# Local attention: the order of TensorE's work within a step, and the place of ScalarE's value copy beside a table load

**Profiler page.** How to read it: one execution, slowest core, us unless ns; L and a number is a source line. 1 busy time by engine, 2 the same in 40 slices (tenths; PEclk the granted TensorE clock), 3 DMA queues, 4 the chain that set the end, 5 groups by cost and what they waited for, 6 DMA issues and landing times. The chain is left out here.

```text
span 4347.4 us, 128585 instructions
## 1 busy us (share of the span) xinstructions
PE 4061.2 (93%) x53847; PEld 2019.5 (46%) x53847; DVE 3351.6 (77%) x5020; ACT 2915.0 (67%) x7325; POOL 2390.7 (55%) x1684
## 2 busy tenths in 40 slices
PE   5998999999999999998979999999999999987897
PEld 3223555545555554553435555455554555543443
DVE  3776888888888888885658888888888888865664
ACT  2765777777777777774557777777777777755554
POOL 3314766666666666664227666667666666641120
PEclk7999999999999999998999999999999999999998
DMA  4121000000000000001220000000000000000110
GB/s 166 57 60 31 2 22 7 2 21 7 22 7 2 22 7 2 2 2 57 64 65 2 2 21 7 21 7 4 24 2 21 7 2 2 2 10 18 50 58 8
DMA packets 68917, 97.79 MB, mean 22 GB/s; under 512 B 34472, under 2 KB 58756, under 8 KB 62340
## 3 DMA queue, kind: packets, MB, share of 16 engines
q1 hardware_dynamic: 67476, 83.28, 6.4%
q10 hardware_dynamic: 864, 6.29, 0.4%
HBM read 72.18 MB, written 16.78 MB: 20 GB/s over the span
## 5 line engine op out<-in xcount | busy, mean ns | idle before, releaser
L402 POOL TENSOR_TENSOR ra<-ra,rb 128x1024 f32<-128x1024 f32 x384 | 927.7, 2416 | 328.7 <-DVE rb L741 328.6
L416 POOL TENSOR_TENSOR qkr<-ra,inv 128x1024 f32<-128x1024 f32 x384 | 731.3, 1904 | 612.7 <-ACT inv L680 609.0
L448 PE MATMUL ps<-wvo,xs 128*32 128x512 f32 x6144 | 820.9, 606 | 72.3 <-ACT vs L602 72.3
L493 PE MATMUL ps<-wq,xs 128*128 128x512 f32 x1536 | 749.7, 611 | 7.2 <-DVE rb L741 4.5
L653 ACT ACTIVATE pr<-ps,neg 128x64 f32<-128x64 f32 x3072 | 670.3, 338 | 7.1 <-DVE neg L718 7.1
L602 ACT ACTIVATE vs<-ps 128x512 f32<-128x512 f32 x768 | 451.2, 588 | 226.7 <-PE ps L448 225.7
L515 PEld LDWEIGHTS ps<-kt,qt 64*32 64x32 f32 x24576 | 359.6, 107 | 293.2 <-issue 290.3
L718 DVE TENSOR_REDUCE neg<-ps 128x8 f32<-128x512 f32 x384 | 263.7, 687 | 279.2 <-PE ps L515 272.7
L493 PEld LDWEIGHTS ps<-wq,xs 128*128 128x128 f32 x1536 | 275.6, 192 | 434.7 <-issue 335.9
L738 DVE TENSOR_TENSOR ra<-ps,rope 128x1024 f32<-128x1024 f32 x384 | 451.8, 1177 | 23.4 <-ACT sq L627 16.2
L1505 DVE TENSOR_REDUCE nm<-ps 128x1 f32<-128x512 f32 (+3 forms) x768 | 378.3, 549 | 117.6 <-PE ps L1270 115.2
(11 more groups left out here) (251 smaller groups left out, 6203.4 us busy)
## 6 DMA issues: line engine op xcount, KB each, us to landing
wq<-in_L_ffn_Wqkv SPq DMA_DIRECT2D x12, 1024.0 KB, 5.2
wvo<-wvo_scratch SPq DMA_DIRECT2D x12, 1024.0 KB, 4.8
wvo_scratch<-pt ACTq DMA_DIRECT2D x6, 1024.0 KB, 4.1
w<-in_L_ffn_W SPq DMA_DIRECT2D x12, 341.0 KB
qs<-norm_pieces SPq DMA_DIRECT2D x9, 384.0 KB
ks<-norm_pieces SPq DMA_DIRECT2D x9, 384.0 KB
qs<-latent_pieces SPq DMA_DIRECT2D x9, 384.0 KB
ks<-latent_pieces SPq DMA_DIRECT2D x9, 384.0 KB
```

Source lines behind the costliest of these rows:

```text
L402: pool.tensor_tensor(ra[:, m % 2, :, :], ra[:, m % 2, :, :], rb[:, :, :], ALU.add).then_inc(sum_done.sem, 1)
L416: pool.tensor_tensor(qkr[:, m % 2, :, :].rearrange("p s (h c) -> p (s h) c", c=HD), ra[:, m % 2, :, :].rearrange("p s (h c) -> p (s h) c", ...
L448: last = pe.matmul(VP[32 * j:32 * j + 32, :], xs[:, turn % 2, v * WIN:v * WIN + WIN], wvo[l % 2][:, j, :], start=True, stop=True)
L493: last = pe.matmul(PJ[:, qk, :], xs[:, turn % 2, t * P:t * P + P], wq[l % 2][:, at:at + 512], start=True, stop=True)
```

**Old kernel.**

| | before |
|---|---|
| time, median of 3 runs | 4350.73 us (4345.05 to 4351.43) |
| time of the profiled execution | 4349.36 us |
| its span | 4347.4 us |
| mean granted clock of TensorE, share of full speed | 0.97 |
| PE busy | 4061.2 us (93%) |
| DVE busy | 3351.6 us (77%) |
| ACT busy | 2915.0 us (67%) |
| POOL busy | 2390.7 us (55%) |

**Task.**

```python
DIM, DEPTH, HEADS, DIM_HEAD, WINDOW = 128, 6, 16, 64, 32

def attn_layer(x, Wqkv, qs, ksc, Wo):
    qkv = x @ Wqkv
    q, k, v = jnp.split(qkv, 3, -1)
    ...
    q = l2norm(q) * qs
    k = l2norm(k) * ksc
    ...
    q = q * cos * scale + rotate_half(q) * sin * scale
    k = k * cos * inv + rotate_half(k) * sin * inv
    out = local_attention(q, k, v)      # windows of 32, each sees itself and the one before
    ...
    return out @ Wo

def ffn_layer(x, g, bln, W1, b1, W2, b2):
    ...
    hg = xn @ W1 + b1
    a, gate = jnp.split(hg, 2, -1)
    return a * jax.nn.gelu(gate, approximate=False) @ W2 + b2

for i in range(DEPTH):
    x = attn_layer(shift_tokens(x), Wqkv[i], q_scale[i], k_scale[i], Wo[i]) + x
    x = ffn_layer(shift_tokens(x), ln_g[i], ln_b[i], W1[i], b1[i], W2[i], b2[i]) + x
```

**Patch.** TensorE's list in a step is reordered. The second value product (`values(2 * m + 1)`) moves from behind the transposes to just behind the output product. The product for the mean of the feed-forward layer's norm (at `ff_turn(k, 5)`) moves from between the first value and the output product to behind the second value. On ScalarE, in the step with the Gelu, the copy of the first value moves ahead of the Gelu, and the Gelu's table is loaded by an instruction of its own ahead of that copy.

```diff
@@ tensor
             m = item(k, 0)
             if m is not None:
                 values(2 * m)
-            if (a := ff_turn(k, 5)) is not None:
-                pe.wait_ge(fs_done.sem, fs_done.at(a + 1))
-                pe.matmul(FB, core.mean_w[:, :], fs[:, :], start=True, stop=True).then_inc(mean_ready.sem, 1)
             m = item(k, LAG_AV)
             if m is not None:
...
                 last.then_inc(av_ready.sem, 1)
+            m = item(k, 0)
+            if m is not None:
+                values(2 * m + 1)
+            if (a := ff_turn(k, 5)) is not None:
+                pe.wait_ge(fs_done.sem, fs_done.at(a + 1))
+                pe.matmul(FB, core.mean_w[:, :], fs[:, :], start=True, stop=True).then_inc(mean_ready.sem, 1)
             if (a := ff_turn(k, 7)) is not None:
                 pe.wait_ge(gate_kept.sem, gate_kept.at(3 * a + 1))
                 gate(a, 1)
...
                 last.then_inc(tk_ready.sem, 1)
-            m = item(k, 0)
-            if m is not None:
-                values(2 * m + 1)
             if (a := ff_turn(k, 3)) is not None:
@@ scalar
+            if ff_turn(k, 9) is not None:
+                act.preload_act_table(ACT.Gelu)
+            if m is not None:
+                keep_values(2 * m)
             if (a := ff_turn(k, 9)) is not None:
                 act.wait_ge(gate_kept.sem, gate_kept.at(3 * a + 3))
                 if a:
...
                 act.activation(gl[:, 0:2, :], graw[:, 0:2, :], ACT.Gelu)
                 act.activation(gl[0:FF_ROWS[2], 2, :], graw[0:FF_ROWS[2], 2, :], ACT.Gelu).then_inc(gelu_done.sem, 1)
                 act.preload_act_table_set("natural_log_exp_and_others")
-            if m is not None:
-                keep_values(2 * m)
```

**After the run.** The kernel now needs 2.2% less time.

| | before | after |
|---|---|---|
| time, median | 4347.89 us (4343.95 to 4351.43, 4 runs) | 4247.77 us (4244.96 to 4258.6, 4 runs) |
| PE busy | 4061.2 us (93%) | 3985.3 us (94%) |
| DVE busy | 3351.6 us | 3340.7 us |
| ACT busy | 2915.0 us | 2923.9 us |

The ratio is 0.978 (95% interval 0.9764 to 0.9796): 100 us less. The profiled execution of after is the slowest of its four, 4258.6 us.

The account below looks back on a forecast made before the run. The prediction took TensorE as the limit in the local attention stages: 4350.7 less 55 us for the tile-shape order and 48 us for the Gelu step gives about 4248 us, range 4190 to 4305.

Parts of the forecast that it names:

- TensorE is the limit: Local attention stages: TensorE sets the pace, issuing nearly without a gap; its only weighty wait is 72.3 us on ScalarE's copy.
- A change of shape costs about 0.11 us, two of them 0.22 in each step: TensorE's order: second value ahead of the transposes removes two tile-shape changes per step, 0.22 us, 384 times, 84 us.
- New waits of 0.05 to 0.1 us in each step, and VectorE holding the shortest steps back: Second value waits 0.05 to 0.1 us per step for ScalarE's copy; VectorE, 77% busy, limits shortest steps; 55 us kept.
- The Gelu step: 1.0 us of 1.5 saved, 0.5 left as a wait: Copy behind the first table load ends earlier; of the 1.5 us wait some 0.5 stays, saving 48 x 1.0, 48 us.
- first term: The order by tile shape in TensorE's steps: 84 us from fewer shape changes, 55 us kept after new waits and VectorE.
- The sum of 4248 us: Whole kernel: 4350.7 less 55 for the shape order and 48 for the Gelu step, about 4248 us.
- The strongest way to the slower side, each second value waiting 0.35 us for its copy, 4375 us: ScalarE's late square of the projections delays each copy 0.35 us, later transposes delay scores: about 4375 us; chance of slower 0.07.

**Why the prediction was right, and which of its terms were off.**

The prediction was 4248 us; measured were 4247.8 us, against 4347.9 before. A step is counted here from its first projection to that of the next step, a turn has eight steps, and step lengths are means over 44 of the 48 turns. The main cause: TensorE sets the pace in the local attention stages, and it lost time there in two places that the change shortens. One was a wait of 1.4 us, and 2.0 us in every fourth turn, in nearly all of the 48 Gelu steps, for a ScalarE copy that stood behind two table loads and the Gelu; moving only the copy and the first load, with TensorE's order as before, took 62 of the 97 to 100 us (4283.0 against 4344.9 us). The other is the change between 32-column tiles and 128x128, with two such changes and back in most steps; the new order with one and back is worth the other 33 to 35 us on top (0.978 against 0.9856 of the time before). That is a net figure: by the step lengths the order took 1.26 us from the seven other steps of a turn and gave 0.59 back in the Gelu step. Without ScalarE's part it is a loss: TensorE's order alone took 4456.5 us, 112 more than before.

**TensorE is the limit.** Right. In the plain step, which holds nothing of the feed-forward layer, the traces show no gap of TensorE, before or after, and each 0.1 us between two of its starts shows in the step's length.

**A change of shape costs about 0.11 us, two of them 0.22 in each step.** The mechanism was right, the sum over a step too small. Each place was read from starts: leaving the 32-column tiles costs 0.09 (output product to its follower, 0.99 against 0.90 us), entering them 0.09 (k's transposes to their follower, 0.53 against 0.44), and the projections that came right behind a value took 0.10 us more than those behind 128x128 work (1.91 against 1.81 us to the scores). That last place was missed by the prediction. Together 0.28 us. The prediction also counted the same saving in every step, but in the step with the mean of the norm the mean's product, 128x128 work, stood between two products of 32-column tiles. There two pairs of changes went, and it fell from 8.02 to 7.46 us: 0.56 us, or 27 us in 48 turns, twice what a pair costs elsewhere. The other way round, one more pair of changes, with the output product put between the two sets of transposes, made five of the eight steps longer by 0.25 to 0.35 us, and not the one step whose count it left alone. The Trainium skill, page "TensorEngine Tiling (Array Packing)", section "Key Properties", says that changing the tiling mode drains the engine, while going from one tile to another of the same mode does not. The traces agree in direction: the value products, four 32-column tiles, run into the output product of the same shape after 0.88 us, and into 128x128 work only after 0.99.

**New waits of 0.05 to 0.1 us in each step, and VectorE holding the shortest steps back.** Wrong in kind: the waits were not spread over the steps. The plain step went from 6.73 to 6.55 us, shorter by just the shapes' 0.18 us (its projections already stood behind 128x128 work), and VectorE holds back nothing in it. The copy has no slack there, as the second value starts 0.05 us after its end in every step; but the second value follows the output product after 0.90 us, and the output product the first value after 0.88, so a wait is about 0.02 us at most (an estimate from these two distances), and it is netted in the 0.09 above. The waits that count stand together in few steps. In the step with the norm's variance three add up to 0.50 us (its median is 8.97 us, where 8.47 would be left without them). One of them is in the timeline of the changed kernel: ScalarE's square of the centred values (line 677) comes later, since the mean's product does, and the variance product waits for it; then the second value waits for a copy that stands behind the norm's logarithm and exponential:

```profile
1709.90 0.62 ACT L677 ACTIVATE fq<-fc 128x512 f32<-128x512 f32 x1
...
1710.58 1.12 PE L520 MATMUL ps<-fq,mean_w 128*128 128x512 f32 x2
...
1712.46 0.63 ACT L632 ACTIVATE fq<-fq 128x512 f32<-128x512 f32 x1
...
1713.00 0.58 ACT L602 ACTIVATE vs<-ps 128x512 f32<-128x512 f32 x1
...
1713.63 0.64 PE L448 MATMUL ps<-wvo,xs 128*32 128x512 f32 x4
```

The square ends at 1710.52 and the variance product starts at 1710.58; the copy ends at 1713.58 and the second value starts at 1713.63. So this step, which would be 0.38 us shorter by its shapes, became 0.12 us longer. In the step with the W2 product the transposes of z now stand right behind k's transposes and wait 0.22 us for VectorE's sum into z. Over the seven steps outside the Gelu step the shapes gave about 2.1 us a turn and the waits took about 0.9; the net is 1.3 us a turn by the mean lengths of the steps (about 0.1 of it is clock), or 63 us in 48 turns. With the 0.18 us of the Gelu step it is 1.5 us a turn, or 72 us. The prediction kept 55 us, 84 less 29: both sizes were too small, and their errors partly cancelled.

**The Gelu step: 1.0 us of 1.5 saved, 0.5 left as a wait.** The mechanism was right, the remaining wait was larger: this is the term that was mis-sized. The copy did land behind the first table load, but the second value, now ahead of a feed-forward product and the transposes, is due while the load still runs. By the starts its wait was 1.45 us in 32 of 44 Gelu steps and 2.05 in 10, and is now 0.81 and 1.35 in the same steps: on the mean 0.90 us stayed where the prediction had 0.5. The step went from 10.24 to 9.36 us, 0.88 a turn or 42 us in 48 turns. But 0.18 of this is the shapes', which the prediction had counted under its first term, so the wait and the clock gave 0.70 a turn, or 34 us, where it had 48.

About 0.2 us of the 0.70 is TensorE's clock, which the prediction left out (the medians of the step differ by 0.68 us, the means by 0.88): in the kernel before, 8 stretches in 44 turns ran at the 1.2 GHz level, 27 us of time in all. Each of the eight follows one of the ten waits of 2.0 us for the copy (behind one of these the granted clock was 0.54 in 3.7 us), and none follows a wait of 1.4 us; in the changed kernel there is none, and its waits are at most 1.3 us. With TensorE's order alone the wait was 3.5 us, and stretches at that level made up 198 us of the 44 turns.

The Trainium skill, page "ScalarE: Activation LUTs", section "What ACT_TABLE_LOAD costs", gives about 1283 ns for a table load; the traces agree with 1.28 us. The page adds a drain of about 1380 ns to each switch. In the traces this does not show on ScalarE: a load begins 0.02 us after the instruction before it ends, and the next begins 0.01 us after the load (medians of 97 loads). Nothing was taken off the loads: both are still there, and the change only puts the copy behind the first of them.

**The sum of 4248 us.** It came within 0.3 us, and that is luck: with 72 instead of 55 us for the order of the shapes and 34 instead of 48 for the Gelu step, the two errors stand against each other. These two add up to 106 us, as they are scaled up from 44 turns; both stages whole shrank by 100.1 us.

**The strongest way to the slower side, each second value waiting 0.35 us for its copy, 4375 us.** It did not come in the ordinary steps. A wait for the copy is what made TensorE's order alone slow, but behind the Gelu and two table loads and not behind the square of the projections, and in one step of eight, with 3.5 us a time.

**The two parts are not a sum.** The prediction added 55 and 48 us. It left 0.5 us of wait for the earlier second value, but did not say that the order alone would lose time. Measured, ScalarE's part alone gives 62, TensorE's order alone minus 112, and both 97 to 100 us. With ScalarE's part alone the Gelu step is 8.77 us, shorter than the 9.36 of the changed kernel, because the second value behind the transposes finds its copy long done. The new order gives 0.59 us of that back in the Gelu step and takes 1.26 us from the other seven: 0.67 a turn, 32 us in 48 turns, beside the 33 to 35 measured. A list with the new order in seven steps and the second value behind the transposes in the Gelu step alone was not run; by these lengths it would save up to 28 us more, which is an estimate.

What stays open: how the cost of a change of shape splits between an engine that empties and weights that are loaded later was not measured, nor was the mean's product moved on its own. With the second value between the transposes of q and those of k, which brings the second pair of changes back and leaves the mean's product in its new place, the kernel took 4261.4 us, and the step with the mean was 7.69 us against 8.02 with ScalarE's part alone: 0.33 us a turn for that product. The mean granted clock differs between executions of one kernel (0.969 to 0.977 in the four of the changed one), and the 5 to 10 us that totals and stages differ by were not followed further.

**What to carry to other kernels.**

Where one engine issues without a gap, read the distance between the starts of its neighbours for each pair of kinds, not the busy times: on TensorE, work of one tile shape put together saved about 0.28 us for each pair of changes. Before moving a product that shares a bank with its predecessor, look at what clears the bank and at where that stands in the other engine's list in the worst step: the same move was worth about 35 us with the copy ahead of the Gelu, and cost 112 us with it behind. Judge it by kinds of step, since the waits that a new order brings gather in one or two of them.

**What the runs showed of the hardware.**

- From the start of four fp32 products of 128*32 tiles with 512 columns each it is 0.88 us to the next work of 32-column tiles, and 0.99 to 1.00 us to 128x128 work. From the start of four 128x128 transposes it is 0.44 us to more 128x128 work when such work also stands ahead of them, 0.49 when 32-column work does, and 0.53 to 0.59 us to 32-column work.
- A wait of TensorE once a turn of 65 to 70 us, with hardly a gap elsewhere, was followed by no stretch at the lower clock after 32 waits of 1.4 us, and by one after 8 of 10 waits of 2.0 us (kernel before, 44 turns). With waits of 3.5 and 4.1 us there were 37 such stretches in 44 turns, in one of which the same feed-forward product took 2.08 instead of 1.13 us.
- A product that has to wait for a copy of its bank starts 0.05 us after the copy ends. From the first value's start over the copy to the second value's it is 1.78 us at the least (all plain steps of the changed kernel).
- A copy on ScalarE between the load of the Gelu's table and the Gelu cost no further load: the Gelu started 0.49 us after the copy's start (1671.59 to 1672.08), overlapping its end.
